# A fused two-convolution, two-attention, two-expert-mixture kernel: rebuilt order of TensorE's work, shorter group norms and expert weights prepared later

### What does this kernel compute?

```python
x = x + conv(gn(x))          # einsum('bchw,ocr,rhw->bohw', gn(x), mat1 * Alpha, mask), 8 masks
x = x + attention1(gn(x))    # 1x1 qkv with biases, one head of 64 channels, 256 positions
t = tokens(x)                # 256 tokens of 64 channels an image
t = t + attention2(ln(t))    # 8 heads of 8, 4 key heads, rotary, causal; Wo
t = t + experts2(ln(t))      # 8 experts 64-256-64 with gelu, the 2 largest logits
t = t + attention3(ln(t))    # one causal head of 64
t = t + experts3(ln(t))      # as above, with a layer norm of its own in each expert
# gn: 32 groups of 2 channels over 256 positions; ln: over 64 channels
```

### What does the change do?

- The loads: the image's partner half is no longer loaded (a lane shuffle of the statistics stands for it); the small constants are split into a `front` and an `ident` pack, and a `bias` pack is taken out of `late`. The convolution's pack stays on ScalarE's queue behind the mask rows.
- The norms: the epsilon is a third member of the statistics that are aggregated, so the separate addition goes. The first group norm scales only the 4 alphas on GpSimd, and the convolution's weights are then made by 4 ScalarE activations, each released by itself. In the second one the statistics of both channels of a group are summed by one matmul and aggregated once.
- TensorE's list: the products for the biases and gate weights go from the second attention to the first, the centred weights of the second attention go behind the first scores, and the later layer's `first_weights(1, e)` go from the second attention into the first mixture, with their copies on VectorE. The mask matmuls of the second attention are spread out, and the matmuls for warmth are renumbered (13 instead of 7 at the start, fewer in the third attention).
- ScalarE no longer has the tiny Exp ahead of the third attention's exponential.

```diff
-    "ident": (("ident", 128), ("groupavg", 128), ("signs", CONTRASTS), ("fold", C)),
+    "front": (("fold", C), ("groupavg", 128), ("signs", MEMBERS - 1)),
+    "ident": (("ident", 128),),
     "attn1": (("wq1", C), ("wk1", DUP * C), ("bq1", 1), ("bk1", 1), ("bo1", 1)),
     "attn1v": (("wv1", DUP * C), ("wo1", DUP * C), ("bv1", 1)),
     "attn2": (("wqkv", (QK + NKV) * HD), ("rope", 2 * HALF * HD), ("wo2", C), ("mask_mn", 128), ("mask_nm", 128)),
-    "late": (("wg2", E), ("wg3", E), ("bg2", E), ("bg3", E), ("b1_2", E * CH), ("b1_3", E * CH), ("b2_2", EP), ("b2_3", EP),
+    "bias": (("b1_2", E * CH), ("b1_3", E * CH), ("wg2", E), ("wg3", E), ("bg2", E)),
+    "late": (("bg3", E), ("b2_2", EP), ("b2_3", EP),
...
         def keep_warm(pe, at, count):
 
-            moving = zeros[:, :].unsqueeze(1).to_broadcast([128, 4, 128])
+            one = nc.const_aps.tensor(1.0, [128, 1], BF16)
             for _ in range(count):
-                pe.matmul(bank(at), zeros[:, :], moving, start=True, stop=True, skip_group_check=True)
+                pe.matmul(bank(at), one.to_broadcast([128, 128]), one.to_broadcast([128, 512]), start=True, stop=True, skip_group_check=True)
...
         def ln_moments(dve, ch, i, h):
-            ch.step(dve.bn_stats(st[:, i, h, :], tokens(i, h)))
+            ch.step(dve.bn_stats(st[:, i, h, 0:2 * TUPLE], tokens(i, h)))
             ch.done()
-            ch.step(dve.bn_aggr(mv[:, i, h, :], st[:, i, h, :]))
-            ch.done()
-            dve.tensor_scalar(lvar[:, i, h, 0:1], mv[:, i, h, 1:2], TWICE_EPS if i == 3 else LN_EPS, None, ALU.add).then_inc(n.mv[i], 1)
+            dve.bn_aggr(mv[:, i, h, :], st[:, i, h, :]).then_inc(n.mv[i], 1)
...
-        W1_BANKS = ((7, 1), (4, 5))
+        W1_BANKS = ((1, 7), (0, 0))
 
         def w1_at(l, e):
             return bank(W1_BANKS[l][e // 2])[:, HID * (e % 2):HID * (e % 2) + HID], e % 2 == 0
 
-        WARM = {"start": 7, "masks": 2, "variance": 2, "moments": 1, "group": 2, "first_scores": 1, "first_values": 1,
-                "second_scores": 1, "third_scores": 2, "third_probabilities": 1, "third_values": 3, "third_turned": 1, "third_query": 1}
+        WARM = {"start": 13, "masks": 1, "variance": 2, "convolved": 1, "group": 4}
         MASK_BANKS = (1, 2, 3, 5)
-        FILLS = 10
+        FILLS = 15
...
         def _(sp):
-            sp.dma_start(Xg[:, 0:HW], a["x"][:, 0:HW]).then_inc(ld.x, 16)
-            sp.dma_start(Xg[:, HW:], a["x"][:, HW:2 * HW]).then_inc(ld.partner, 16)
+            sp.dma_start(Xg[:, :], a["x"][:, 0:HW]).then_inc(ld.x, 16)
+            sp.dma_start(packs["front"][:, :], a["front"]).then_inc(load["front"], 16)
+            sp.dma_start(packs["attn1"][:, :], a["attn1"]).then_inc(load["attn1"], 16)
             sp.dma_start(packs["ident"][:, :], a["ident"]).then_inc(load["ident"], 16)
-            sp.dma_start(packs["attn1"][:, :], a["attn1"]).then_inc(load["attn1"], 16)
             sp.dma_start(packs["attn1v"][0:C, :], a["attn1v"][0:C, :]).then_inc(load["attn1v"], 16)
+            sp.dma_start(packs["bias"][:, :], a["bias"]).then_inc(load["bias"], 16)
             sp.dma_start(packs["attn2"][:, :], a["attn2"]).then_inc(load["attn2"], 16)
...
-            gp.tensor_tensor(conv_a[:, :, :], part("conv", "m1").rearrange("p (j o) -> p j o", j=NJ),
-                             part("conv", "alpha").unsqueeze(2).to_broadcast([128, NJ, C]), ALU.mult).then_inc(s.conv_a, 1)
-            gp.wait_ge(s.gn1_var, 1)
-            gp.wait_ge(s.fills, FILLS)
-            gp.tensor_tensor(rstd0[:, :], var0[:, :], nhalf[:, 0:1], ALU.pow).then_inc(s.gn1_rstd, 1)
+            gp.wait_ge(s.gn1_rstd, 1)
+            gp.tensor_scalar(conv_g[:, :], part("conv", "alpha"), rstd0[:, 0:1], None, ALU.mult).then_inc(s.conv_g, 1)
+            gp.wait_ge(load["front"], 16)
+            sign = part("front", "signs")
+            for i, factor in ((0, 1.0), (1, -1.0)):
+                gp.tensor_scalar(by_side[:, :, i:i + 1].rearrange("p k i -> p (k i)"), sign[:, 0:2], factor, 1.0, ALU.mult, ALU.add).then_inc(s.sides, 1)
+            gp.wait_ge(s.sides, 2)
+            gp.tensor_tensor(member[:, :, :], by_side[:, 0, :].unsqueeze(2).to_broadcast([128, 2, 2]),
+                             by_side[:, 1, :].unsqueeze(1).to_broadcast([128, 2, 2]), ALU.mult).then_inc(s.member, 1)
+            gp.tensor_scalar(cent[:, :], fold, 1.0 / C, None, ALU.subtract).then_inc(s.cent, 1)
+            gp.tensor_scalar(less0[:, :], fold, fold[:, 0:1], None, ALU.subtract).then_inc(s.cent, 1)
...
+            gp.wait_ge(s.gn2_mv, 1)
+            gp.tensor_tensor(rstd1[:, :], mv1[:, 1:2], nhalf[:, 0:1], ALU.pow).then_inc(s.gn2_rstd, 1)
...
-            pe.wait_ge(s.conv_w, 1)
             for j in range(NJ):
+                pe.wait_ge(s.conv_w, j + 1)
                 pe.wait_ge(s.xm, j + 1)
...
+            pe.wait_ge(s.fills, FILLS)
+            pe.matmul(bank(5)[:, 0:MEMBERS * 2 * TUPLE], ones[0:1, :], eps_row[0:1, :, :, :].rearrange("p m t k -> p (m t k)"),
+                      start=True, stop=False, skip_group_check=True)
+            keep_warm(pe, 0, WARM["convolved"])
...
+            pe.wait_ge(s.gn2_st, 2)
+            pe.matmul(bank(5)[:, 0:MEMBERS * 2 * TUPLE], part("front", "groupavg"), by_member[:, :, :].rearrange("p m t -> p (m t)"),
+                      start=False, stop=True, skip_group_check=True).then_inc(s.gn2_ps, 1)
...
+            keep_warm(pe, 0, WARM["group"])
+            first_query()
+            first_keys()
+            bias_products()
+            keep_warm(pe, 5, 1)
+            first_v()
+            first_scores()
+            centred_weights()
+            first_base()
+            first_weights(0, 0)
+            first_weights(0, 1)
+            first_turned(0)
+            first_turned(1)
+            first_weights(0, 2)
+            first_values(0)
+            first_weights(0, 3)
+            first_values(1)
+            second_tokens(0)
+            mask_first(0)
+            second_tokens(1)
+            second_projected(0)
+            second_projected(1)
+            mask_first(3)
+            mask_first(1)
+            mask_first(2)
+            second_turned(0)
+            second_turned(1)
+            second_scores(0)
+            mask_second()
+            second_scores(1)
             with_maxima(0)
             turned_masks(0)
             turned_scores(0)
...
-            pe.wait_ge(b.ex, 1)
-            pe.wait_ge(load["late"], 16)
-            pe.wait_ge(s.cent, 2)
-            pe.matmul(bank(PROJ_BANK)[:, 0:C], part("late", "wq3")[0:C, :], part("late", "wk3")[0:C, :], start=True, stop=True)
-            at = columns("late", "wg2").start
-            pe.matmul(bank(PROJ_BANK)[0:C, C:C + 2 * E], less0[0:C, :], packs["late"][0:C, at:at + 2 * E], start=True, stop=False, skip_group_check=True)
-            pe.matmul(bank(PROJ_BANK)[0:C, C:C + E], ident[0:1, 0:C], part("late", "bg2")[0:1, :], start=False, stop=True, skip_group_check=True)
-            at = columns("late", "b1_2").start
-            pe.transpose(bank(PROJ_BANK)[0:2 * E * CH, PX:2 * PX], packs["late"][:, at:at + 2 * E * CH], ident).then_inc(s.wg_ps, 1)
             valued(0, 0)
             turned_masks(1)
             turned_scores(1)
-            pe.wait_ge(ld.w1_3, 32)
-            pe.wait_ge(s.turn_lng, 2)
-            for e in range(EP):
-                first_weights(1, e)
-            pe.wait_ge(s.wg, 1)
-            pe.wait_ge(s.b1T, 1)
             projected(0)
             valued(1, 0)
+            pe.wait_ge(b.t, 1)
+            pe.matmul(bank(PROJ_BANK)[:, 0:C], part("late", "wq3")[0:C, :], part("late", "wk3")[0:C, :], start=True, stop=True).then_inc(s.wqk3_ps, 1)
             valued(1, 1)
-
-
-            def outputs(k, step):
-                for r in range(2):
-                    mix_outputs(pe, k, step, r)
-
             mix_turn(pe, 0)
+            first_weights(1, 0)
             mix_logits(pe, 0)
-            mix_hidden(pe, 0, 0)
-            mix_hidden(pe, 0, 1)
+            mix_hidden(pe, 0, 0, 0)
+            mix_hidden(pe, 0, 0, 1)
+            mix_hidden(pe, 0, 1, 0)
+            first_weights(1, 1)
             projected(1)
+            mix_hidden(pe, 0, 1, 1)
+            mix_outputs(pe, 0, 0, 0)
             mix_gates(pe, 0)
-            outputs(0, 0)
+            mix_outputs(pe, 0, 0, 1)
             mix_outputs(pe, 0, 1, 0)
             mix_turn(pe, 1)
             mix_outputs(pe, 0, 1, 1)
+            mix_logits(pe, 1)
+            mix_hidden(pe, 1, 0, 0)
             mix_fold(pe, 0, 0)
-            mix_logits(pe, 1)
-            mix_hidden(pe, 1, 0)
             mix_fold(pe, 0, 1)
-            mix_hidden(pe, 1, 1)
+            mix_hidden(pe, 1, 0, 1)
+            first_weights(1, 2)
+            first_weights(1, 3)
+            mix_outputs(pe, 1, 0, 0)
+            mix_hidden(pe, 1, 1, 0)
             mix_gates(pe, 1)
-            outputs(1, 0)
             third_turn(pe, 0)
+            mix_hidden(pe, 1, 1, 1)
```

(182 more changed lines are left out.)

373 lines of the change are left out of this document (189 added, 184 removed).

### What did one profiled run look like?

The page is one execution under the profiler, slowest core; times in us unless marked ns, Lnnn a source line. Parts: engine busy times, 40 slices in busy tenths (PEclk is TensorE's granted clock), DMA queues, the critical chain, the costliest instruction groups (busy, mean ns, idle before and its releaser), DMA issues.

```text
span 84.2 us, 1720 instructions; the slowest of 8 cores (79.1 to 84.2 us)
## 1 busy us (share of the span) xinstructions
PE 72.7 (86%) x668; PEld 48.8 (58%) x668; DVE 36.5 (43%) x134; ACT 31.8 (38%) x72; POOL 19.5 (23%) x54
## 2 busy tenths in 40 slices
PE   5996999999979996999579099994999899899970
PEld 2231895645537653565368078893774388689750
DVE  0283042132733484340592612275267757558051
ACT  0702021335250416209947220156811049825800
POOL 7207009710220000000470400005002450650200
PEclk9999999999975999659995555599999999999999
DMA  1889999700000000000000000000000000000000
GB/s 27 146 211 184 231 228 243 261 27 0 0 0 0 0 0 0 8 4 0 4 6 2 0 12 0 0 0 0 0 8 0 0 0 0 0 0 8 16 0 16
DMA packets 2100, 3.45 MB, mean 41 GB/s; under 512 B 580, under 2 KB 1580, under 8 KB 2092
## 3 DMA queue, kind: packets, MB, share of 16 engines
q1 hardware_dynamic: 1872, 3.20, 16.6%
q10 hardware_dynamic: 156, 0.14, 0.7%
q0 software_dynamic: 64, 0.01, 0.2%
HBM read 3.26 MB, written 0.07 MB: 40 GB/s over the span
## 4 chain that ended last, share of the span: by engine, by line
PE 52%; issue 27%; DVE 9%; POOL 8%; ACT 1%; DVEq 0%; POOLq 0%; ACTq 0%
PE PS L383 11%; PE PS L301 9%; POOL ln_rstd L244 3%; PE PS L404 3%; PE PS L231 3%; PE PS L357 3%; PE PS L659 3%; PE PS L627 2%; DVE ln_st L235 2%; PE PS L275 2%; DVE ln_mv L237 1%; POOL m_spread L351 1%; PE PS L479 1%; PE PS L284 1%; DVE ln_var L239 1%
## 5 line engine op out<-in xcount | busy, mean ns | idle before, releaser
L244 POOL TENSOR_TENSOR ln_rstd<-ln_var,nhalf 128x1 f32<-128x1 f32 x8 | 4.4, 552 | 43.6 <-DVE ln_var L239 43.6
L231 PE MATMUL PS<-zeros 128*128 128x512 bf16 x24 | 10.3, 536 | 1.0 <-POOL zeros L532 1.0
L383 PE MATMUL PS<-m_hid,w 128*64 128x128 f32 x128 | 10.7, 317 | 0.0
L301 PE MATMUL PS<-m_xT,wc 64*128 64x128 f32 x128 | 10.5, 296 | 0.0
L308 ACT ACTIVATE m_hid<-PS 128x512 f32<-128x512 f32 x16 | 8.8, 592 | 4.2 <-PE PS L301 4.2
L383 PEld LDWEIGHTS PS<-m_hid,w 128*64 128x64 f32 x128 | 8.2, 158 | 1.6 <-issue 1.1
L301 PEld LDWEIGHTS PS<-m_xT,wc 64*128 64x128 f32 x128 | 9.0, 198 | 0.1
L393 DVE SCALAR_TENSOR_TENSOR m_tmp<-PS,pack_late,m_gb 128x128 f32<-128x128 f32 x16 | 4.9, 346 | 8.6 <-PE PS L383 6.3
L357 PE MATMUL PS<-pack_ident,m_spread 128*128 128x128 f32 x16 | 3.1, 323 | 3.6 <-POOL m_spread L351 3.6
L231 PEld LDWEIGHTS PS<-zeros 128*128 128x128 bf16 x24 | 2.5, 121 | 4.3 <-issue 2.9
L1056 DVE TENSOR_REDUCE b_turned<-PS 128x8 f32<-128x1024 f32 (+1 forms) x2 | 3.5, 1760 | 3.0 <-PE PS L735 2.6
(11 more groups left out here) (194 smaller groups left out, 126.5 us busy)
## 6 DMA issues: line engine op xcount, KB each, us to landing
w<-in_w_dram SPq DMA_DIRECT2D x4, 256.0 KB, 8.3
w<-in_w_dram SPq DMA_DIRECT2D x2, 512.0 KB, 10.7
Xg<-in_x_dram SPq DMA_DIRECT2D x2, 128.0 KB, 2.9
pack_attn<-in_attn_dram SPq DMA_DIRECT2D x1, 240.0 KB, 7.0
pack_late<-in_late_dram SPq DMA_DIRECT2D x1, 180.0 KB, 9.1
pack_ident<-in_ident_dram SPq DMA_DIRECT2D x1, 161.5 KB, 4.5
pack_conv<-in_conv_dram ACTq DMA_DIRECT2D x1, 130.0 KB, 4.7
pack_attn<-in_attn_dram SPq DMA_DIRECT2D x1, 97.5 KB, 4.6
```

Source lines behind the costliest of these rows:

```text
L231: pe.matmul(bank(at), zeros[:, :], moving, start=True, stop=True, skip_group_check=True)
L244: gp.tensor_tensor(lrstd[:, i, h, 0:1], lvar[:, i, h, 0:1], nhalf[:, 0:1], ALU.pow).then_inc(n.rstd[i], 1)
L301: last = pe.matmul(bank(HID_BANK + 2 * step + r)[:, PX * i:PX * i + PX], wc1[l][half_rows(r), e, 128 * c:128 * c + 128], xpT[half_rows(r), ...
L383: last = pe.matmul(y_at(p)[half_rows(i), :], w2[l][:, e, c, :], hid[:, k, CH * e + c, :], start=(c == 0), stop=(c == CH - 1), skip_group_c ...
```

### What were the times without the change?

| | |
|---|---|
| median of 3 timed runs | 88.46 us (86.53 to 89.15) |
| the profiled execution | 85.97 us; span 84.2 us on core 2, the slowest |
| spans of the 8 cores | 79.1 to 84.2 us |
| mean granted TensorE clock | 0.875 to 0.979 by core; 0.899 on core 2 |
| busy on core 2 | PE 72.7 us (86%), DVE 36.5, ACT 31.8, POOL 19.5 |
| chain that ended last | PE 52%, issue 27%, DVE 9%, POOL 8%, ACT 1% |

### What was expected?

The prediction took one chain through TensorE, with short detours over VectorE, GpSimd and ScalarE, to bound the kernel almost everywhere the change acts. Its terms summed to -3.7 us on 88.46, so 84.8 us; range 81.9 to 87.6.

### Did it help?

The edit saved 16.5% of the run time.

| | before | after |
|---|---|---|
| median device time | 88.08 us (86.53 to 89.15) | 72.78 us (72.65 to 72.89) |
| ratio, 95% interval | | 0.835 (0.826 to 0.845) |
| span of the slowest core in the profile | 84.2 us | 71.0 us |
| spans of the 8 cores | 79.1 to 84.2 us | 69.7 to 71.0 us |
| mean granted clock by core | 0.875 to 0.979 | 0.997 to 1.000 |

What follows compares the result with a forecast made beforehand.

Steps and rivals of the forecast that it cites:

- the opening: Up to the convolution's end: four small scalings follow the same load, but 13 warming matmuls hold back the mask products; -0.8 us.
- The second group norm: From the convolution's end to the first query, 4.3 us before: two additions, a squaring and a reduction gone; -1.8 us.
- The first attention: Centred weights between scores and probabilities, +1.5 us, and masks spread ahead of the second attention's transposes, -0.8 us.
- centred weights: First attention: formerly in the norm's shadow, now between scores and probabilities, where TensorE is in demand; +1.5 us.
- spread masks: Masks spread ahead of the second attention's transposes; -0.8 us.
- The second attention: The later layer's weight products, 1.94 us, no longer stand ahead of the first projection, and bias products are gone; -2.8 us.
- The first mixture: The later layer's weight products return among its passes, where TensorE has some gaps; +1.3 us.
- The table load: Third attention: the exponential's table, 1.28 us a load, is no longer fetched ahead; the wait may hide part; +0.6 us.
- the slower side: Moved products, delayed first attention, table load and low first-mixture clock cost more: about 90.5 us; chance of slower 0.09.
- The layer norms' shorter chain: Layer norms: additions of epsilon, 0.15 us and a semaphore each, leave the chain about five times; -0.9 us.

### Why was the prediction wrong, and by how much?

**The main cause.** The changed kernel is 15.3 us faster (88.08 to 72.78 us), and most of that is TensorE's pace and not less work or fewer waits. The pace is held by fillers, warming matmuls whose results nobody uses, and by an order with fewer gaps. Without any of its 27 fillers the changed kernel takes 83.45 us; with 7 in place of 13 at the start it takes 77.85; and the kernel before, with nothing but the first pass's gates moved ahead of the second half's norm, takes 84.17 against 87.93. In the profile before, all eight cores were at half pace at the first query (14 to 15 us) and stayed there until somewhere between 17 and 22 us: five of them had been so from the first instruction, and three had reached full pace by 5 us and lost it again around a wait of 1.5 us ahead of the convolution. Every core was slow again for several microseconds around its later gaps. After, TensorE has changed over by 6.5 us on every core, doesn't wait ahead of the convolution, and doesn't fall back while it has work.

How that is seen: the same four weight products (64x256) take 1.05 us at the low level and 0.58 at the high one in the chain of waits, and the first query's products 0.62 against 0.44. These are the two levels of 1.2 and 2.4 GHz: in the kernel before, the products took the same 1.12 us in the timeline (0.65 at the high level) on a core whose granted clock read 0.50 and on one where it read 1.00. So the row of the granted clock can't be used until a core has changed over for the first time; on the five cores it read 1.00 through the whole slow opening. The Trainium skill, "TensorE: Matmul & The Clock Gate", section "What's actually happening", says that an engine which has been idle stands at 1.2 GHz by default and is given 2.4 GHz once it has been kept busy; these traces agree, with 0.44 us for each of the 13 first fillers (5.70 in all, core 4) and 0.25 for those behind the mask products. Its section "Seeing it yourself" warns that the recorded clock events aren't to be fully trusted, and this case agrees: two cores of one execution, both recorded at 1.00, are 76.2 and 70.3 us long.

**The step that failed first: the opening, forecast at -0.8 us because 13 fillers "hold back the mask products".** The end of the convolution did move by 0.8 us (10.38 to 9.57), but 0.65 of that is the convolution's own duration, 1.33 us and not 1.98, at the faster pace. The fillers were counted only as a delay, and every later product was priced at the duration that it had in the old trace, whose opening ran at half pace. In the changed kernel with 7 fillers at the start, the three slowest cores, which missed full pace there or lost it again, end 5.5 to 6.3 us later than the four that kept it.

**The second group norm, forecast at -1.8 us.** From the convolution's end to the first query it was 4.34 us and became 2.98, which looks like the forecast. But a core that ran the old norm at full pace took 3.10 us. So of the 1.36 us gained, the new norm accounts for 0.1 and pace for the rest. Behind the group's matmul the arithmetic did get shorter (2.21 to 1.79 us), but the way to that matmul grew (0.89 to 1.19 us), as the product that brings in the epsilon, 0.33 us, now stands ahead of it on TensorE.

**The first attention, forecast at a net +0.7 us** (centred weights +1.5, spread masks -0.8). At equal pace the stretch from the first query to the second attention's first scores grew from 10.6 to 11.4 us: the sum is right, its terms not all. The centred weights took 0.95 us of the chain of waits, and the products for the biases and gate weights, which the forecast took out of the second attention and charged nowhere, took 0.64 here. Against the slowest core of before (13.1 us) the stretch shrank by 1.7, again pace.

**The second attention, forecast at -2.8 us.** On a core at full clock it went from 12.8 to 10.2 us, 2.6 less: right. On the slowest core of before, whose clock fell inside it, 4.2 less.

**The first mixture, forecast at +1.3 us for the weight products moved into it: the stretch went the other way.** From its first turn to the third attention's first turn it fell from 17.8 to 12.1 us on the slowest core. Two things were missed. TensorE stood still for 2.20 us ahead of the gate products, since GpSimd's spreading of the gates queued behind the second half's norm; and around that stall the granted clock stood at 0.50 (1.2 GHz) from about 44.5 to 54.6 us. With the gates moved ahead alone, the kernel before takes 12.3 us for this stretch on its best cores: 2.0 less for the stall and 3.6 less for the clock. The moved products, 1.94 us in the old trace, cost no more than was forecast: the next stretch, into which some of the mixture's work now reaches, grew from 13.7 to 14.8 us, and both together are 0.8 us longer than the old order's would be at full pace without the stall.

**The table load, forecast at +0.6 us.** It cost nothing: the load ran while ScalarE was waiting, although no instruction asks for it ahead of time, and ended before the value it was needed for was there. It took 1.28 us, as the Trainium skill has it ("ScalarE: Activation LUTs", section "What ACT_TABLE_LOAD costs", about 1283 ns). The same section counts about 2.66 us for a whole switch, with a drain; here the next activation started 1.29 us behind the load's start (33.90 and 35.19 us), and the measurement decides.

**The sum.** Pieced together from the best cores of the runs, the old order at full pace throughout would span 35.99 (to the mixture's first turn) + 14.28 + 13.74 + 10.37 = 74.4 us. This is an estimate, as no single run showed it. The change spans 71.0, so of the 13.2 us between the two profiles about 9.8 are pace, and 3.4 are order, waits and arithmetic. That lies close to the 3.7 forecast by luck. Compared at full pace, the opening and the second group norm gave nothing (12.54 and 12.55 us to the first query, on two cores whose fillers ended at the same time) where 2.6 were forecast, and the stall, which had no term, gave 2.0. The forecast named the clock only as a danger of the slower side and gave it no price on the faster one, though the page before showed it near 0.5 in the slices around the stall. Even on the slower side its named terms add up to 87.6 us, and the other 2.9 up to its 90.5 were the clock's, unsaid.

**What stays open.** The layer norms' shorter chain, forecast at -0.9 us, wasn't tried alone. Neither was the order of the second attention put back in the changed kernel; its 2.6 us is read from two traces. And no run put the fillers of the opening and the earlier gates into the old order together, so the 9.8 us of pace are not rebuilt from that side: alone they gave 3.0 and 3.8 us.

### What carries over to other kernels?

Before summing durations from a trace, find out at which pace each was taken: compare equal instructions early and late in the span, above all in the first tens of microseconds, where the recorded clock may read 1.00 while products take twice their time. Price a stall of the matrix engine twice, once for its length and once for the slow stretch around it (here 2.0 and 1.6 to 3.6 us), and look first for whose queue the awaited value stands in. Fillers at the start are worth their delay if the work behind them leaves few gaps: six more took the changed kernel from 77.85 to 72.78 us, and gave about 3 us with a wide scatter in the old order, which let the pace drop again. A core that reaches full pace early gains nothing if it then waits: look at the first gap behind the fillers too.

### What did the runs show of the hardware that was not expected?

- The record of the granted clock shows no slow opening on a core that has not yet changed over: with 7 fillers in the changed kernel, cores with a mean of 1.000 spanned 75.8 and 76.2 us, and one of 0.999 spanned 70.3 us. Once a core had reached full pace and lost it, the record showed 0.50 for products of the same length (1.12 us).
- Full pace, once reached, was lost at waits of 1 to 1.6 us in the opening: on three cores of the kernel before around 1.49 to 1.57 us ahead of the convolution, with the change's opening in the old order at 1.25 and 1.37 us, and with 7 fillers in the changed kernel at 1.05 us. One core with 1.03 us kept it, and one lost it behind three shorter waits (0.66, 0.35 and 0.33 us), so the length of one wait doesn't decide it.
- Whether a core reaches full pace in a marginal opening differs between cores and executions of one program: with 7 fillers one execution took 72.74 us and three took 77.8 to 78.2. With 13, four executions lay within 0.24 us.
- Fillers of zeros and of ones hold the pace alike (87.93 and 87.76 us).
